# Selective scan of a four-layer hybrid: three of four state groups turned by TensorE, four direct pairs spread over a step, loads in another order

## The chip, the cores and the metric

The kernel runs as one program on the 8 cores of one Trainium2 chip. Cores 0 to 3 work on the first image, cores 4 to 7 on the second. The four cores of an image split some later stages between them, but each of them does the whole of the first layer for its image, so the part of the kernel that this document is about is the same work on all eight cores. The metric is the device time of the slowest core, in microseconds (us).

## The reference, cut to what matters

The reference is a stack of four layers on an image batch of 2 x 64 x 64 x 128 floats. Only the first layer is touched by the change; its core is a selective scan in four directions over the L = 4096 pixels, with 256 channels and 16 states for each channel:

```python
xc = silu(conv(xi) + conv_b)                     # (b, 256, 64, 64)
x_flat = xc.reshape(b, d, L)                     # rows
x_t = transpose(xc, (0, 1, 3, 2)).reshape(b, d, L)   # columns
xs = concat([x_hwwh, flip(x_hwwh)])              # K = 4 directions
x_dbl = einsum('bkdl,kcd->bkcl', xs, x_proj_w)   # 8 + 16 + 16 rows
dts, Bs, Cs = split(x_dbl, [8, 24])
delta = softplus(einsum('bkrl,kdr->bkdl', dts, dt_w) + dt_bias)
for each pixel:                                  # h: (b, 4, 256, 16)
    h = exp(delta * A) * h + (delta * x) * B
    y = sum over the 16 states of h * C
y = y + Ds * xs                                  # then the four directions are added
```

## The kernel before, in words

`scan_layer` runs, for its image, `conv_branch` (the convolution, whose result `xc` stays in SBUF), `selective_scan` and `gated_output`. The change is in the first two.

`selective_scan` cuts each of the four directions into CB = 8 pieces of CH = 512 pixels, which makes T = 32 steps. With the partitions as 4 states x 32 channels, the 256 channels x 16 states are 32 tiles of 128 x 512. Two tiles (f = 0, 1) make a pair, so each step has 16 pairs, n = 0 to 15. A pair is one group of four states and one quad `q` of channel blocks. What each engine does for a pair:

- ScalarE (`@block.scalar`, L936) takes exp(delta * A) of both tiles into a ring of four tiles `da`: two in PSUM for even pairs (`ps_da`), two in SBUF for odd ones (`da_sb`). It then saves the last column of the pair before as the start of the next step (`save`, L895).
- The inflow delta * x * B of a pair is made in one of two ways. For the 8 odd pairs it is *turned*: ScalarE multiplies u = delta * x, with pixels on partitions, by B into `ub` (`scale_turned`, L884, 16 instructions for a group of states), and TensorE transposes `ub` into PSUM `ps_inflow` (`turn`, L716). For the 8 even pairs it is *direct*: one multiplication of the replicated `u_rep` by `b_rep` into the tile `h` itself (`scale_direct`, L640), five times a step on GpSimd (`POOL_N`) and three times on VectorE.
- VectorE runs the recurrence of both tiles with two scan instructions (L1027), which read `da`, the start and the inflow and write `h`, a ring of HR = 8 pairs.
- GpSimd multiplies `h` by C in place (L1057).
- TensorE sums the four states of `h` into the accumulator `ps_y` (`add_y`, L733), LAG = 3 pairs behind in its own order.

Beside the pairs each step prepares the next ones: ScalarE and VectorE compute softplus in pieces (L805 to L839, and L977 to L994, five VectorE instructions for each half, at n = 2 and 7), TensorE projects (L656), expands dt (L676) and turns u (L689). At n = 3 (`PUT`) ScalarE copies the finished `ps_y` into `y` (`put_y`, L900); only then does TensorE start the sum of the next step with an identity multiplication by `y` (L728). Each engine works off its instructions in the order in which its block writes them; semaphores couple the engines.

SyncE (`@block.sync`) issues all loads of a step from one queue: the projected rows go to DRAM (`store_rows`), come back broadcast as `b_rep` (one load for each half of the step) and `c_rep` (one for each group), and `delta` and `u` are replicated over the partitions as `d_rep` and `u_rep` (`xt<-poly` in the profile), quad by quad in turn, four DMAs each.

The lines

```python
POOL_N = (2, 4, 6, 10, 14)
...
def is_turned(n):
    return n % KINDS == 1
...
act.wait_ge(scanned, 2 * x + 2)          # save
pool.wait_ge(state_saved, x + 1)         # the multiplication by C
```

set which pairs are direct, and couple ScalarE and GpSimd to each scan.

## Time and profile before

| what | us |
|---|---|
| median of 3 runs | 3130.12 |
| lowest and highest of them | 3125.85, 3202.1 |
| the profiled execution itself | 3122.62 |
| its span on the slowest core (core 0) | 3120.8 |
| spans of the other cores | 3094.6 to 3116.6 |

The profiled execution's time is what its runs are compared by; the span is from the first to the last instruction on its slowest core, 1.8 us less. The trace is of core 0. "Busy" of an engine is the time in which at least one of its instructions was running; records of neighbouring instructions overlap by some 0.05 to 0.1 us, so the sum over groups of instructions is above the engine's busy time, and the distance between two starts is the better price of an instruction.

### The profile page before, as it was taken

The page shows a single profiled execution, that of the slowest core. Times are in us where ns is not written, and L with a number is a line of the kernel's source. Part 1 is how long each engine was busy: PE and PEld are TensorE (multiplying, and loading weights), DVE is VectorE, ACT ScalarE, POOL GpSimd, SP SyncE. Part 2 cuts the span into 40 slices and gives each one's busy share as a digit, 9 for nine tenths or more (in the row PEclk, how much of TensorE's full clock was granted, in tenths as well). Part 3 has the DMA queues.
Part 4 walks back from the last instruction along what each step waited for, and adds up shares of the span by engine and source line. Part 5 has one row for each costly group of instructions (what it writes and reads, how often), then busy time and mean ns, then how long its engine had stood idle before and what let it go on. Part 6 is the DMA issues. An engine that isn't in the chain of part 4 may idle for free. (4 is left out here: it accounts for less than half of the span.)

```text
span 3120.8 us, 42511 instructions; the slowest of 8 cores (3094.6 to 3120.8 us)
## 1 busy us (share of the span) xinstructions
PE 2376.4 (76%) x13857; PEld 1218.6 (39%) x13857; DVE 2490.0 (80%) x2828; ACT 2248.4 (72%) x4231; POOL 2014.3 (65%) x937
## 2 busy tenths in 40 slices
PE   6667767768777767777776666776999999977766
PEld 3222222222222222222222222343799999943223
DVE  6778999999999999899999996774566666568883
ACT  2278787878888887888877775366466776659993
POOL 3269999999999999999999887000466555400001
PEclk9777887888888887888888878998999999989997
DMA  6053444535344443535344342003344444100000
GB/s 201 38 125 93 112 114 97 123 81 131 95 116 110 103 120 90 129 86 128 98 112 111 79 115 58 18 1 81 90 83 86 86 86 86 35 13 1 1 1 7
DMA packets 145021, 260.56 MB, mean 83 GB/s; under 512 B 22664, under 2 KB 81688, under 8 KB 143264
## 3 DMA queue, kind: packets, MB, share of 16 engines
q1 hardware_dynamic: 144800, 257.85, 34.8%
q8 instruction: 110, 1.80, 0.3%
q14 instruction: 111, 0.91, 0.1%
HBM read 112.40 MB, written 11.14 MB: 40 GB/s over the span
## 5 line engine op out<-in xcount | busy, mean ns | idle before, releaser
L1057 POOL TENSOR_TENSOR h<-h,c_rep 128x1024 f32<-128x1024 f32 x512 | 1200.4, 2370 | 105.6 <-ACT state L895 105.4
L1027 DVE TENSOR_TENSOR_SCAN h<-da_sb,state,ps_inflow 128x512 f32<-128x512 f32 x448 | 546.1, 1259 | 59.3 <-issue 32.3
L733 PE MATMUL ps_y<-h,common_sb 128*32 128x512 f32 x2048 | 576.0, 737 | 17.2 <-POOL h L1057 17.2
L1027 DVE TENSOR_TENSOR_SCAN h<-ps_da,state,h 128x512 f32<-128x512 f32 x448 | 547.0, 1262 | 40.4 <-issue 34.4
L716 PE MATMUL ps_inflow<-common_sb,ub_tok 128*128 128x128 f32 x2048 | 378.6, 328 | 260.5 <-DVE h L1027 259.4
L640 POOL TENSOR_TENSOR h<-xt,b_rep 128x1024 f32<-128x1024 f32 x160 | 461.7, 2885 | 69.5 <-DMA xt<-poly 67.4
L716 PEld LDWEIGHTS ps_inflow<-common_sb,ub_tok 128*128 128x128 f32 x2048 | 267.5, 165 | 566.4 <-DVE h L1027 305.4
L2044 DVE TENSOR_TENSOR z_lo<-s_ps_z,z_hi 128x512 fp32r<-128x512 f32 x512 | 318.0, 684 | 196.0 <-ACT z_hi L2015 196.0
L884 ACT ACTIVATE ub_tok<-u_rows,b_tok 128x256 f32<-128x256 f32 x1024 | 452.1, 497 | 3.9 <-ACT u_rows L846 0.4
L2015 ACT ACTIVATE z_hi<-s_ps_z 128x512 fp32r<-128x512 f32 x512 | 265.0, 604 | 156.5 <-PE s_ps_z L1960 156.5
L2052 POOL TENSOR_TENSOR x_lo<-x_in,x_hi 128x512 fp32r<-128x512 f32 x32 | 41.2, 1287 | 464.7 <-ACT x_hi L2000 464.7
L895 ACT ACTIVATE state<-h 128x2 f32<-128x2 f32 x512 | 102.6, 200 | 328.8 <-DVE h L1027 327.6
L936 ACT ACTIVATE da_sb<-d_rep,neg_a 128x512 f32<-128x512 f32 x512 | 338.6, 710 | 0.0
L936 ACT ACTIVATE ps_da<-d_rep,neg_a 128x512 f32<-128x512 f32 x512 | 330.7, 680 | 0.0
L1981 PE MATMUL s_ps_o<-z_hi,m_hi 128*128 128x256 f32 x1024 | 303.2, 296 | 0.2 <-DVE z_lo L2044 0.2
L1982 PE MATMUL s_ps_o<-z_lo,m_hi 128*128 128x256 f32 x1024 | 289.8, 283 | 0.0
L1983 PE MATMUL s_ps_o<-z_hi,m_lo 128*128 128x256 f32 x1024 | 289.1, 282 | 0.0
L2620 POOL TENSOR_TENSOR gpart<-glate 128x256 f32<-128x256 f32 x8 | 5.8, 725 | 398.1 <-ACT glate L2575 397.7
L2269 ACT ACTIVATE th<-th 128x4096 f32<-128x4096 f32 (+3 forms) x80 | 235.9, 3022 | 7.5 <-DVE th L2324 7.5
L2324 DVE TENSOR_SCALAR th<-g_rep,f_bias 128x1024 f32<-128x1024 f32 (+7 forms) x320 | 188.6, 655 | 41.9 <-PE ps_s L2303 41.5
L640 DVE TENSOR_TENSOR h<-xt,b_rep 128x1024 f32<-128x1024 f32 x96 | 200.0, 2083 | 7.6 <-DMA xt<-poly 7.6
L1981 PEld LDWEIGHTS s_ps_o<-z_hi,m_hi 128*128 128x128 f32 x1024 | 195.5, 191 | 17.2 <-DVE z_lo L2044 0.4
(354 smaller groups left out, 4042.1 us busy)
## 6 DMA issues: line engine op xcount, KB each, us to landing
d_rep<-delta SPq DMA_DIRECT2D x512, 128.0 KB, 3.1
xt<-poly SPq DMA_DIRECT2D x512, 128.0 KB, 3.0
c_rep<-staged_bc SPq DMA_DIRECT2D x128, 256.0 KB
phi_in<-phi_table SPq DMA_DIRECT2D x128, 256.0 KB, 6.0
b_rep<-staged_bc SPq DMA_DIRECT2D x64, 256.0 KB
x_in<-x_rows SPq DMA_DIRECT2D x128, 64.0 KB, 5.9
xt<-in_x_cm_dram SPq DMA_DIRECT2D x8, 512.0 KB, 7.9
m_plus<-in_m_plus_dram SPq DMA_DIRECT2D x4, 1024.0 KB, 6.1
```

The lines of the kernel that those rows point to most:

```text
L640: return eng.tensor_tensor(h[x % HR][:, :, :], u_rep[:, q], halves(b_rep[:, hf, :], 2), ALU.mult)
L716: mm = pe.transpose(ps_r[f][:, i * P:(i + 1) * P], ub[hf][:, i, f * QUADS + q, :], identity)
L733: pe.matmul(ps_y[part * DB:(part + 1) * DB, f, :], cm("sum4"), h[x % HR][:, f, :], start=False, stop=(n >= PAIRS - KINDS * QUADS + KINDS * ...
L884: ins = act.activation(ub[hf][:, i, :, part * DB:(part + 1) * DB], u_tok[:, i, :].rearrange("p (g c) -> p g c", c=DB), ACT.Copy, scale=b_t ...
L936: act.activation(da[v % RING][:, :], d_rep[:, q, f, :], ACT.Exp, scale=neg_a[:, t // CB, f, n:n + 1]).then_inc(da_ready, 1)
L1027: dve.tensor_tensor_scan(h[x % HR][:, f, order], da[v % RING][:, order], inflow, start, ALU.mult, ALU.add).then_inc(scanned, 1)
L1057: pool.tensor_tensor(h[x % HR][:, :, :], h[x % HR][:, :, :], halves(c_rep[:, g, :], 2), ALU.mult).then_inc(hc_ready, 1)
L1981: pe.matmul(out, hi, z, start=(kh == 0 and k == 0 and kind == 0), stop=False)
L1982: pe.matmul(out, hi, rest, start=False, stop=False)
L1983: mm = pe.matmul(out, lo, z, start=False, stop=(kh == 1 and k == KH - 1 and kind == 1))
L2015: act.activation(columns_of(z_hi, c, tile).bitcast(R32), bank(c, tile), ACT.Copy).then_inc(z_rounded, 1)
L2044: dve.tensor_tensor(columns_of(z_lo, c, tile).bitcast(R32), bank(c, tile), columns_of(z_hi, c, tile), ALU.subtract).then_inc(z_split, 1)
```

## The change

`GROUP` and `QUAD` are tables that say which pair stands at place n of a step. Pairs 0, 4, 8 and 12 are direct, all of state group 0; the other twelve are turned, groups 1, 2 and 3 one after the other. Direct inflow goes into two tiles `direct` of its own and is multiplied by GpSimd alone, four pairs ahead (`POOL_LEAD`); VectorE has none of it left. The decay of direct pairs goes to `ps_even`, that of turned ones to four SBUF tiles. The turned inflow alternates between two pairs of PSUM banks. GpSimd now saves the state (a copy of 128 x 2 before its multiplication by C), no longer ScalarE. The ring `h` is 6 pairs, `LAG` 4, `PUT` 5. `conv_branch` stores `xc` to DRAM, by rows as it is made and once more by columns, so `xc` leaves SBUF; each step loads its piece twice (`xc_weigh` for VectorE and for the start of y, `xc_project` for the projection). For the first 8 steps the sum in `ps_y` starts from `skip` x `xc_weigh`, so the pass that filled `y` before the scan is gone. SyncE's order is: c of group 1, all of u, b, `xc_weigh`, all of d, `xc_project`, c of groups 0, 2, 3.

```diff
-POOL_N = (2, 4, 6, 10, 14)
+DIRECT_N = (0, 4, 8, 12)
...
-HR = 8
...
-LAG = 3
-PUT = 3
+HR = 6
+LAG = 4
+PUT = 5
...
+                def keep(c):
+
+                    act.wait_ge(half_done, 2 * c + 2)
+                    act.dma_start(xc_maps[0][:, :, c * CH:(c + 1) * CH],
+                                  xc[:, :, c * ROWS:(c + 1) * ROWS, :].rearrange("p f h w -> p f (h w)")).then_inc(rows_kept, 16)
+                    act.activation(xc_cols[:, :, :, c * ROWS:(c + 1) * ROWS].rearrange("p f w h -> p f h w"),
+                                   xc[:, :, c * ROWS:(c + 1) * ROWS, :], ACT.Copy).then_inc(cols_ready, 1)
...
                         if n == 0:
                         if t:
                             pe.wait_ge(y_added, t)
-                        else:
-                            pe.wait_ge(y_started, 1 + CB)
                         for half in range(2):
-                            pe.matmul(ps_y[:, half, :], identity, piece(y, t, half), start=True, stop=False)
+                            if t < CB:
+                                pe.wait_ge(skip_ready, 3)
+                                pe.wait_ge(weigh_loaded[t % 2], 16 * (t // 2 + 1))
+                                mm = pe.matmul(ps_y[:, half, :], skip[:, half, :], xw[t % 2][:, half, :], start=True, stop=False)
+                            else:
+                                mm = pe.matmul(ps_y[:, half, :], identity, piece(y, t, half), start=True, stop=False)
...
+                            if is_turned(n):
+                                if turned_before(t, n) >= 2:
+                                    act.wait_ge(scanned, 2 * two_turned_back(x) + f + 1)
+                            elif x >= 2:
+                                act.wait_ge(scanned, 2 * (x - 2) + f + 1)
...
-                        if x:
-                            save(x - 1)
...
-                        if n < NEXT:
-                            scale_turned(t, 1, part_of(QN * TILES, n, NEXT))
...
+                        if n < 10:
+                            scale_turned(t, 2 + n // 5, part_of(QN * TILES, n % 5, 5))
+                        elif n >= 11 and t + 1 < T:
...
+                            scale_turned(t + 1, 1, part_of(QN * TILES, n - 11, 5))
...
-                        if n + 1 < PAIRS:
-                            scale(t, n + 1)
-                        elif t + 1 < T:
-                            scale(t + 1, 0)
...
+                        pool.wait_ge(scanned, 2 * x + 2)
+                        pool.tensor_copy(state[:, :, n:n + 1], h[x % HR][:, :, last:last + 1]).then_inc(state_saved, 1)
                         later, nn = divmod(n + POOL_LEAD, PAIRS)
...
+                        if nn in DIRECT_N and t + later < T:
+                            scale_direct(t + later, nn)
                         pool.wait_ge(c_loaded[g], 16 * (t + 1))
                         pool.wait_ge(state_saved, x + 1)
...
-                    load_b(t, 0)
-                    for g in range(KINDS):
-                        load_c(t, g)
+                    load_c(t, 1)
                     for q in range(QUADS):
-                        sp.wait_ge(delta_ready, 2 * t + 2)
-                        if t:
-                            sp.wait_ge(da_ready, 2 * ((t - 1) * PAIRS + HALF + KINDS * (q + 1)))
-                        replicate(d_rep, delta, q, d_loaded)
                         sp.wait_ge(u_ready, 2 * t + 2)
                         if t:
-                            wait_direct(sp, t - 1, HALF + KINDS * q)
+                            sp.wait_ge(dbx_ready, direct_before(t - 1, DIRECT_N[q] + 1))
                         replicate(u_rep, u, q, u_loaded)
-                    load_b(t, 1)
-                    for g in range(KINDS, NG):
+                    load_b(t)
+                    if t + 1 < T and t:
+                        load_weigh(t + 1)
+                    sp.wait_ge(delta_ready, 2 * t + 2)
+                    for q in range(QUADS):
+                        if t:
+                            sp.wait_ge(da_ready, 2 * ((t - 1) * PAIRS + last_of(QUAD, q) + 1))
+                        replicate(d_rep, delta, q, d_loaded)
+                    if t + 3 < T:
+                        load_project(t + 3)
+                    for g in (0, 2, 3):
                         load_c(t, g)
```

GpSimd's order from the first pairs of the second step on (`h0` to `h7` are the ring, `xt` is `u_rep`), before:

```order
L1057 TENSOR_TENSOR h5<-h5,c_rep 128x1024
L640 TENSOR_TENSOR h2<-xt,b_rep 128x1024
L1057 TENSOR_TENSOR h6<-h6,c_rep 128x1024
L1057 TENSOR_TENSOR h7<-h7,c_rep 128x1024
L640 TENSOR_TENSOR h4<-xt,b_rep 128x1024
L1057 TENSOR_TENSOR h0<-h0,c_rep 128x1024
L1057 TENSOR_TENSOR h1<-h1,c_rep 128x1024
```

and in the changed kernel:

```order
L1054 COPY state<-h0 128x2
L1046 TENSOR_TENSOR direct0<-xt,b_rep 128x1024
L1060 TENSOR_TENSOR h0<-h0,c_rep 128x1024
L1054 COPY state<-h1 128x2
L1060 TENSOR_TENSOR h1<-h1,c_rep 128x1024
L1054 COPY state<-h2 128x2
L1060 TENSOR_TENSOR h2<-h2,c_rep 128x1024
L1054 COPY state<-h3 128x2
L1060 TENSOR_TENSOR h3<-h3,c_rep 128x1024
L1054 COPY state<-h4 128x2
L1046 TENSOR_TENSOR direct1<-xt,b_rep 128x1024
```

A copy now stands before each multiplication by C, and one direct multiplication stands with each fourth pair, where there were five in a step, unevenly.

TensorE's order around the start of the sum for the second step (L728 in the kernel before, L745 in the changed one; L676 and L692 expand dt, L716 and L732 turn an inflow, L733 and L753 sum a pair), before:

```order
L716 MATMUL ps_inflow0<-common_sb,ub_tok0 128x128 x4
L716 MATMUL ps_inflow1<-common_sb,ub_tok0 128x128 x4
L733 MATMUL ps_y<-h7,common_sb 32x512 x2
L728 MATMUL ps_y<-y_b0,common_sb 128x512 x2
L733 MATMUL ps_y<-h0,common_sb 32x512 x2
L676 MATMUL ps_p<-xd_rows,dt_w 128x512
L716 MATMUL ps_inflow0<-common_sb,ub_tok0 128x128 x4
L716 MATMUL ps_inflow1<-common_sb,ub_tok0 128x128 x4
```

and in the changed kernel:

```order
L732 MATMUL ps_odd0<-common_sb,ub_tok1 128x128 x4
L732 MATMUL ps_odd1<-common_sb,ub_tok1 128x128 x4
L745 MATMUL ps_y<-xc_weigh1,skip_diag 128x512 x2
L753 MATMUL ps_y<-h4,common_sb 32x512 x2
L692 MATMUL ps_p<-xd_rows,dt_w 128x512
L732 MATMUL ps_even0<-common_sb,ub_tok2 128x128 x4
L732 MATMUL ps_even1<-common_sb,ub_tok2 128x128 x4
```

The row of starting, adding, expanding and turning is the same; the pair whose inflow is turned behind it is n = 5 before and n = 6 now, while the copy on ScalarE that releases it moved from n = 3 to n = 5.

## Rows read from the trace of the kernel before

**Rows 1.** Busy time of each engine (us, instructions) in the scan and inside it.

```profile
178.10:1925.60 1747.50, 1251.53 (x4806) 448.69 (x4806) 1618.26 (x1429) 1396.57 (x3063) 1639.85 (x669) 0.82 0.44 106
400.00:1700.00 1300.00, 946.87 (x3628) 334.76 (x3628) 1204.59 (x1075) 1055.07 (x2314) 1230.63 (x503) 0.83 0.45 108
```

**Rows 2.** Groups of GpSimd, 400 to 1700 us: busy us, mean ns, idle before.

```profile
L1057 POOL TENSOR_TENSOR h<-h,c_rep 128x1024 f32<-128x1024 f32 x383 | 896.7, 2366 | 67.5 <-ACT state L895 67.3
L640 POOL TENSOR_TENSOR h<-xt,b_rep 128x1024 f32<-128x1024 f32 x120 | 349.8, 2915 | 1.9 <-ACT state L895 1.7 <-issue 0.2
```

**Rows 3.** GpSimd in order of time: start, us, xcount, idle before it.

```profile
1035.69 9.32 POOL L1057 TENSOR_TENSOR h<-h,c_rep 128x1024 f32<-128x1024 f32 x4
1044.98 3.33 POOL L640 TENSOR_TENSOR h<-xt,b_rep 128x1024 f32<-128x1024 f32 x1
...
1052.91 2.35 POOL L640 TENSOR_TENSOR h<-xt,b_rep 128x1024 f32<-128x1024 f32 x1
```

**Rows 4.** Groups of VectorE, 400 to 1700 us.

```profile
L1027 DVE TENSOR_TENSOR_SCAN h<-da_sb,state,ps_inflow 128x512 f32<-128x512 f32 x333 | 406.0, 1259 | 44.2 <-issue 24.4 <-ACT da_sb L936 19.7
L640 DVE TENSOR_TENSOR h<-xt,b_rep 128x1024 f32<-128x1024 f32 x72 | 141.6, 1967 | 0.0
...
L994 DVE TENSOR_TENSOR poly<-ps_p,xc_b 128x512 f32<-128x512 f32 x48 | 42.1, 877 | 1.7
```

**Rows 5.** Groups of ScalarE, 400 to 1700 us.

```profile
L884 ACT ACTIVATE ub_tok<-u_rows,b_tok 128x256 f32<-128x256 f32 x762 | 336.7, 497 | 2.7
...
L895 ACT ACTIVATE state<-h 128x2 f32<-128x2 f32 x382 | 76.4, 200 | 229.4 <-DVE h L1027 229.0
```

**Rows 6.** ScalarE, 1889 to 1892 us, in order of time.

```profile
1889.21 0.19 ACT L895 ACTIVATE state<-h 128x2 f32<-128x2 f32 x1
1889.31 0.89 ACT L884 ACTIVATE ub_tok<-u_rows,b_tok 128x256 f32<-128x256 f32 x2
...
1890.11 1.32 ACT L936 ACTIVATE da_sb<-d_rep,neg_a 128x512 f32<-128x512 f32 x2
...
1891.34 0.21 ACT L895 ACTIVATE state<-h 128x2 f32<-128x2 f32 x1
```

**Rows 7.** One hand-over of `ps_y`, all engines, in order of time.

```profile
1002.84 1.91 ACT L900 ACTIVATE y_b<-ps_y 128x1024 f32<-128x1024 f32 x1
...
1004.55 0.87 ACT L884 ACTIVATE ub_tok<-u_rows,b_tok 128x256 f32<-128x256 f32 x2
...
1004.80 3.68 PE L728 MATMUL ps_y<-y_b,common_sb 128*128 128x512 f32 x4 [3.39 <-ACT y_b L900]
...
1009.44 0.57 ACT L839 ACTIVATE delta<-ps_p 128x512 f32<-128x512 f32 x1
...
1010.12 1.09 PE L676 MATMUL ps_p<-xd_rows,dt_w 8*128 8x512 f32 x2
...
1011.14 1.09 PE L716 MATMUL ps_inflow<-common_sb,ub_tok 128*128 128x128 f32 x8
```

**Rows 8.** Short GpSimd instructions elsewhere in the program.

```profile
L2620 POOL TENSOR_TENSOR gpart<-glate 128x256 f32<-128x256 f32 x8 | 5.8, 725 | 398.1 <-ACT glate L2575 397.7
L2621 POOL TENSOR_TENSOR gpart<-gpart 128x128 f32<-128x128 f32 x8 | 3.6, 456 | 0.6
...
L2877 POOL MEMSET const-float32-1.0<- 128x1 f32 x1 | 0.1, 100 | 0.0
```

**Rows 9.** Start of the scan, in order of time.

```profile
160.41 2.52 SPq L1087 DMA_DIRECT2D d_rep<-delta  x4
...
177.34 1.29 ACT L936 ACTIVATE ps_da<-d_rep,neg_a 128x512 f32<-128x512 f32 x2
...
180.92 2.35 POOL L1057 TENSOR_TENSOR h<-h,c_rep 128x1024 f32<-128x1024 f32 x1 [0.80 <-ACT state L895]
```

**Rows 10.** DMA issues on the page: xcount, KB each, us from issue to landing (median).

```profile
d_rep<-delta SPq DMA_DIRECT2D x512, 128.0 KB, 3.1
...
phi_in<-phi_table SPq DMA_DIRECT2D x128, 256.0 KB, 6.0
```

More of the change, by code:

```diff
@@ L558, in selective_scan @@
         u_tok = p.sb("u_rows", [P, TILES, 2 * P])
-        ub = [p.sb(f"ub_tok{s}", [P, TILES, BLOCKS, QN * DB]) for s in range(2)]
+        ub = [None] + [p.sb(f"ub_tok{g}", [P, TILES, BLOCKS, QN * DB]) for g in range(1, NG)]
+        xw = [p.sb(f"xc_weigh{s}", [P, 2, CH]) for s in range(2)]
+        xp = p.sb("xc_project", [P, 2, CH])
+        skip = p.sb("skip_diag", [P, 2, P])
         d_rep = p.sb("d_rep", [P, QUADS, 2, CH])
@@ L562, in selective_scan @@
         c_rep = p.sb("c_rep", [P, NG, CH])
-        b_rep = p.sb("b_rep", [P, 2, CH])
+        b_rep = p.sb("b_rep", [P, CH])
         h = [p.sb(f"h{s}", [P, 2, CH]) for s in range(HR)]
+        direct = [p.sb(f"direct{s}", [P, 2, CH]) for s in range(2)]
         state = p.sb("state", [P, 2, PAIRS])
@@ L582, in selective_scan @@
         c_loaded = [p.sem(f"c_loaded{g}") for g in range(NG)]
-        b_loaded = [p.sem(f"b_loaded{g}") for g in range(2)]
+        b_loaded = p.sem("b_loaded")
         T = KD * CB
@@ L733, in add_y @@
                         pe.matmul(ps_y[part * DB:(part + 1) * DB, f, :], cm("sum4"), h[x % HR][:, f, :],
[L734 to L746 removed]
+                                  start=False, stop=(n == last_of(QUAD, q))).then_inc(y_summed, 1)
                 project(0)
@@ L964, in _ @@
                 dve.wait_ge(d_ready, 1)
-                dve.tensor_scalar(y[:, 0], xc[:, 0], d_sum[:, 0:1], None, ALU.mult).then_inc(y_started, 1)
-                for c in range(CB):
-                    dve.wait_ge(high_turned, c + 1)
-                    dve.tensor_scalar(y[:, 1, c * ROWS:(c + 1) * ROWS, :],
-                                      ps_y[:, c % 2, :].rearrange("p (h w) -> p h w", w=WW), d_sum[:, 1:2], None,
-                                      ALU.mult).then_inc(y_started, 1)
+                dve.tensor_scalar(skip[:, 0, :], identity, d_sum[:, 0:1], None, ALU.mult).then_inc(skip_ready, 1)
+                for side in range(2):
+                    dve.tensor_scalar(skip[:, 1, side * (P // 2):(side + 1) * (P // 2)],
+                                      identity[:, (1 - side) * (P // 2):(2 - side) * (P // 2)], d_sum[:, 1:2], None,
+                                      ALU.mult).then_inc(skip_ready, 1)
                 def small_or_log(t, half):
@@ L1017, in scan @@
                             dve.wait_ge(turned, 2 * turned_before(t, n) + f + 1)
-                            inflow = ps_r[f][:, order]
+                            inflow = inflow_bank(n, f)[:, order]
                         else:
-                            inflow = h[x % HR][:, f, order]
+                            inflow = direct[direct_before(t, n) % 2][:, f, order]
                         if x >= HR:
@@ L1026, in scan @@
                             start = state[:, f, n:n + 1]
-                        dve.tensor_tensor_scan(h[x % HR][:, f, order], da[v % RING][:, order], inflow, start,
+                        dve.tensor_tensor_scan(h[x % HR][:, f, order], decay(t, n, f)[:, order], inflow, start,
                                                ALU.mult, ALU.add).then_inc(scanned, 1)
@@ L2790, in scan_layer @@
 def scan_layer(nc, cm, wd, d, at, xt, gscale, gshift, chosen):
[L2792 removed]
+    staged = {"rows": nc.dram_tensor("staged_bc", [2, 2 * NS, CH], F32).ap(),
+              "xc": nc.dram_tensor("staged_xc", [2, P, 2, L], F32).ap()}
     with ExitStack() as ctx:
```

261 lines of the change are left out of this document (135 added, 126 removed).

## The prediction

> **What bounds the kernel now.** I read the engines' busy time first, over the whole scan and over a stretch inside it. The window that the first scan opens and the last one closes is 178.1 to 1925.6 us, 1747.5 of the span of 3120.8; over 32 steps that is 54.6 us a step. In 400 to 1700 us GpSimd is busy 1230.6 of 1300 (95%), VectorE 1204.6 (93%), ScalarE 1055.1 (81%), TensorE 946.9 (73%) [rows 1]. The stretch holds 383 multiplications by C, 16 to a step, so 23.94 steps of 54.3 us [rows 2]. Per step the busy times are then GpSimd 51.4, VectorE 50.3, ScalarE 44.1, TensorE 39.6 us. Two engines are nearly full, and the step is 2.9 us longer than the fuller of them.
>
> Next the groups by form. GpSimd's idle time, 67.5 + 1.9 = 69.4 us or 2.9 a step, ends almost wholly with ScalarE's copy of the state (67.3), a small instruction that ScalarE writes behind its two exponentials and that waits for the scan itself [rows 2]. That copy makes ScalarE idle 229.4 us, 9.6 a step [rows 5]: ScalarE may not run ahead of VectorE by more than about a pair. So the kernel is held by GpSimd, with VectorE close behind and a tight chain scan, copy, multiplication.
>
> A multiplication by C takes 9.32 / 4 = 2.33 us when four stand in a row. A direct one takes 2.35 alone and 3.33 to 3.36 in most cases (mean 2.92), where VectorE makes one of its own at the same time, which takes 1.97 us there [rows 2 to 4].
>
> **The change part by part, per step.**
>
> *VectorE.* It loses three direct multiplications of 1.97 us: 50.3 - 5.9 = 44.4 us [rows 1, 4]. The 32 scans (1.26 us each) and the ten instructions of softplus stay. It stops being a bound; what it saves is worth nothing by itself.
>
> *GpSimd.* It had 16 x 2.33 + 5 x 2.92 = 51.9 us by these durations (51.4 by busy time). Now it has 16 x 2.33 = 37.3 and 4 direct ones. With no direct multiplication on VectorE beside them I price those at the undisturbed 2.35: 9.4. Together 46.7; if they kept the mean of 2.92 it would be 49.0. What it gets are 16 copies of 128 x 2 with a wait for each copy before the multiplication. The trace has no such copy on GpSimd. From below: a memset of one element takes 0.10 us. From above: a 128 x 128 instruction takes 0.456, and the dependent one idles 0.6 / 8 = 0.075 before it, 0.53 in all. Between: 128 x 256 takes 0.725 and 128 x 128 takes 0.456, so a two-input instruction with nothing in it would take 0.19, and with the wait 0.26 [rows 8]. I take 0.26, as a copy of two elements is nearest to that: 16 x 0.26 = 4.2, GpSimd 50.9 us (48.3 with 0.10, 55.2 with 0.53).
>
> [...]
>
> *ScalarE.* It loses 16 state copies. One is followed by the next instruction after 0.10 us (1889.21 to 1889.31), so 1.6 us of work. It gains the third turned group, 16 more `ub` instructions of (1890.11 - 1889.31) / 2 = 0.40 us: 6.4. Its exponentials are as many (a pair 1.23 us) [rows 6]. ScalarE 44.1 - 1.6 + 6.4 = 48.9 us. What counts more is what it no longer waits for: 9.6 us a step of idle time go with the copies. It may now be two turned pairs ahead of VectorE, and the work has room.
>
> *TensorE.* Four more turned pairs of 1.09 us (a pair is the 8 matmuls of the last row), at most twice that at the lower clock: 39.6 + 4.4 = 44 us, or 48 [rows 7]. It is no bound in sum, but every pair but four now waits for a turn that stands in its order.
>
> *The hand-over of y.* This is the chain that I expect to count. When ScalarE has copied `ps_y`, TensorE starts the new sum, adds pair 0, expands dt and turns the next inflow. ScalarE's next instruction starts at 1004.55, and dt is expanded at 1010.12 + 1.09 = 1011.21, 6.7 us later [rows 7]. The order of the changed kernel has the same row of work. In that time ScalarE has three `ub` (1.2), the copy of delta (0.5), a pair of exponentials (1.23) and three `ub` (1.2), 4.1 us, and then needs the expanded dt for relu. It waits 2.5 us (0 if TensorE runs faster here, 4 if the sum of pair 0 waits for GpSimd), with the exponentials of pair 7 queued behind. Before, the state copies between hid it. ScalarE's own round is thus 48.9 + 2.5 = 51.4 us. VectorE, which needs the inflow of pair 6 out of the same chain, waits about 4 us there and has 9.9 to spare.
>
> *Where the rounds meet.* GpSimd's 50.9 and ScalarE's 51.4 are close together, coupled through six buffers of `h` instead of eight. The excess over the fullest engine was 2.9 before, mostly the state copy's chain, which is gone. I take half, 1.3 to 1.4: a step of 52.7 us. The ends are 50.9 (nothing lost, the copy of delta hidden) and 55.7.
>
> *Before and after the loop.* The pass that fills y goes, but `xc` must be stored and loaded first; I set these against each other, 5 us either way. The first exponential started at 177.34 although its `d_rep` was issued from 160.41 [rows 9]. Four such DMAs take 2.5 us to issue, so 16 of u put d back by 10 us, to 171, and landing takes 3.1 more [rows 10]: still in time. But c of group 0 now stands behind all of d: 171 + 10 = 181 plus a landing of 3 to 6 us, where GpSimd's first multiplication by C began at 180.9 [rows 9, 10]. That is 5 us, and I carry it: +5 (0 to +12). The last scans are off GpSimd's path as before.
>
> *Sum.* 3122.6 (the profiled execution's own time, 1.8 over its span) + 5 - 32 x (54.3 - 52.7) = 3122.6 + 5 - 51.2 = 3076.4 us. The median of the runs is 7.5 above the profiled execution, the lowest run 3.2; the forecast is put at 3078 us, 1.7% under the median. A step of p us gives about 1390 + 32 p by the same sum.
>
> **The rivals.**
>
> *A: the engines run free.* If the wait for the expanded dt is short, or the copies on GpSimd cost only 0.10 to 0.2 us, nothing but 50 to 51 us of work is left: 1390 + 32 x 50.5 = 3006 us. For it: two of three tight couplings are gone, and the direct multiplications, evenly spread, need no buffer of `h`. Against: two engines at 97% or more of a step have never been seen in this trace.
>
> *B: no change.* The hand-over costs 4 us and more, since it releases one pair later relative to the first inflow that needs it, and ScalarE's round is 53.4 to 54.6. The time is 3099 to 3137 us, around 3120. For it: TensorE is idle 3.4 us before it starts the sum and is slow just behind (3.68 us for four matmuls) [rows 7]. Against: ScalarE had idle time enough before, so no such wait is seen.
>
> *C: slower, by GpSimd's copies.* If one costs as much as a 128 x 128 instruction with its wait, 0.53 us, GpSimd has 55.2 us of work, and with 0.5 to 1 us lost a step is 56 us: 3182 us. It decides from a copy of 0.43 us on (46.7 + 16 x 0.43 + 0.9 = 54.5). For it: GpSimd is the fullest engine, and 16 waits in a chain are added to just that one. Against: the small ones in the trace that need no second input take 0.10.
>
> *D: the loads come late.* b stands behind all sixteen DMAs of u: 16 x 0.63 = 10.1 us to issue, 0.6 for its own, and 3.1 to 6.0 us to land, 14 to 17 us after u is ready [rows 9, 10]. Then come the direct multiplication of the next step's pair 0 (2.35), ScalarE's and VectorE's way from pair 0 to the next u, 9 / 16 x 48.9 = 27.5 with 2.5 of waiting, a scan pair of 2.5, five instructions of at most 0.88 (4.4), less the two pairs (6.1) that ScalarE is ahead [rows 4, 6]. The round is 47 to 50 us, hidden under 51.4. It decides if b lands 20 us after u or later, which needs a crowded queue (1 MB more is loaded a step); at 23 us the step is 56 us, 3182 us.
>
> The Trainium skill (DMA: Bandwidth & Descriptors, Anatomy of one DMA) prices a transfer at about 2.0 us and its bytes at 436 GB/s, by which b's 256 KB would land in 2.6 us; it is stated there for GpSimd's path, and by it D would be further off still. The row of 128 KB shows 3.1 us, against 2.3 by that rule, so the rule is on the low side here [rows 10].
>
> **How the numbers follow.** The forecast (a step of 51.6 to 53.4 us, 3041 to 3099) gets 0.42, A 0.17, B 0.23, C 0.10, D 0.08. About 2% is what a measurement of this kernel can tell from no change; 2% under the median is 3067.5 us, a step of 52.4. Faster by over 2% are A and a little under half of the forecast: 0.37. Slower by over 2% (above 3193, a step of 56.3) are the upper parts of C and D, as their prices are open upwards: 0.11. Within 2%: the rest, 0.52. The range, 3012 to 3145 us, leaves out the end of A and most of C and D.
>
> **What would show it.** Right: a step of 52 to 53.5 us between equal scans; VectorE busy 44 to 45 a step with longer waits; GpSimd still the fullest, direct multiplications all at 2.35 and a copy with its gap at 0.2 to 0.3; in each step a wait of ScalarE before relu at n = 6 of 2 to 3 us that TensorE's expansion ends, and one of VectorE for the inflow of pair 6; first multiplication by C about 5 us later. Wrong: copies of 0.4 us or more; GpSimd waiting for b or c (D); direct multiplications still at 3.3 (the contention was not VectorE's multiplication); no wait at the hand-over; or a change outside of 130 to 1930 us.

## The result

The changed kernel takes 3195.9 us in its profiled execution (before: 3122.6). Its ratio to the kernel before is 1.0206, 95% interval 1.0165 to 1.0248: slower by about 2%, clear of no change, though whether by more than 2% the interval leaves open. It is outside of the forecast's range of 3012 to 3145 us. In some executions one die runs at a lower clock; the ratios here leave those out, and in the four profiles that fell into one (e1, e5, e7, e11) the steps of all eight cores still agree within 1.2%.

First the windows of the changed kernel on its slowest core, core 4: the inner stretch, then the whole scan, to be read against [rows 1].

```profile
400.00:1700.00 1300.00, 944.09 (x4210) 393.41 (x4209) 1021.50 (x961) 1118.34 (x2217) 1119.17 (x823) 0.83 0.49 117
189.70:1998.70 1809.00, 1311.83 (x5826) 547.14 (x5826) 1424.49 (x1334) 1548.98 (x3063) 1557.63 (x1145) 0.83 0.49 115
```

The scan lasts 1809.0 us instead of 1747.5, 56.5 us a step instead of 54.6, and begins 11.6 us later (189.7 against 178.1). That is 61.5 + 11.6 = 73.1 us, the whole difference of the two executions (73.3). No engine is near full any more: VectorE (third pair of numbers) has 1021.5 of 1300, ScalarE 1118.3, GpSimd 1119.2. All three wait. TensorE's granted clock is 0.83 in the inner stretch in both kernels, so the clock is not the cause.

The cores differ a little. So below a step is always (start of the last scan + 2.5 us - start of the first) / 32, as a mean over the eight cores of the profiled execution: 54.44 before, 56.29 after. The first scan starts at 174.0 and 187.6 in that mean.

The groups of the changed kernel in 400 to 1700 us that stand for [rows 2, 4, 5], GpSimd first:

```profile
L1060 POOL TENSOR_TENSOR h<-h,c_rep 128x1024 f32<-128x1024 f32 x366 | 864.4, 2362 | 71.5 <-DMA c_rep<-staged_bc 31.5 <-POOL state L1054 0.4
L1046 POOL TENSOR_TENSOR direct<-xt,b_rep 128x1024 f32<-128x1024 f32 x92 | 216.8, 2357 | 109.4 <-DMA b_rep<-staged_bc 99.4 <-DVE h L1024 10.0
L1054 POOL COPY state<-h 128x2 f32<-128x2 f32 x365 | 69.3, 190 | 0.0
...
L941 ACT ACTIVATE ps_even<-d_rep,neg_a 128x512 f32<-128x512 f32 x182 | 117.9, 682 | 95.7 <-DMA d_rep<-delta 95.7
L814 ACT ACTIVATE relu<-ps_p,wa_sb 128x512 f32<-128x512 f32 x45 | 30.6, 680 | 52.8 <-PE ps_p L692 52.8
```

In each row the words behind the second bar say what ended the idle time. The stretch holds 366 / 16 = 22.9 steps. GpSimd waits 4.3 us a step for B and 1.4 for C (31.5 us; the rest of the 71.5 is the short gap between a copy and the multiplication behind it); ScalarE waits 4.2 for the replicas of delta (`ps_even` is the exponential of a direct pair, and pair 0 is one) and 2.3 for the expanded dt. Before, GpSimd waited for no load in this stretch, and ScalarE only 10.3 us, for replicas of u. The copy row has no idle time, and the direct row has 10.0 us that a scan ends (0.4 a step): GpSimd hardly ever waits for a scan.

The load queue over one round (start, us for issuing, xcount):

```profile
1013.93 10.12 SPq L1112 DMA_DIRECT2D xt<-poly  x16
1024.09 0.58 SPq L1073 DMA_DIRECT2D b_rep<-staged_bc  x1
1024.72 0.59 SPq L1093 DMA_DIRECT2D xc_weigh<-staged_xc  x1
1025.41 11.59 SPq L1112 DMA_DIRECT2D d_rep<-delta  x16
1037.04 0.59 SPq L1101 DMA_DIRECT2D xc_project<-staged_xc  x1
1037.67 5.11 SPq L1073 DMA_DIRECT2D c_rep<-staged_bc  x3
...
1069.89 1.20 SPq L1112 DMA_DIRECT2D xt<-poly  x2
```

What waits for it, GpSimd and ScalarE in order of time:

```profile
1022.86 2.37 POOL L1060 TENSOR_TENSOR h<-h,c_rep 128x1024 f32<-128x1024 f32 x1
1025.17 0.19 POOL L1054 COPY state<-h 128x2 f32<-128x2 f32 x1
1029.70 2.34 POOL L1046 TENSOR_TENSOR direct<-xt,b_rep 128x1024 f32<-128x1024 f32 x1 [4.35 <-DMA b_rep<-staged_bc]
1032.01 2.35 POOL L1060 TENSOR_TENSOR h<-h,c_rep 128x1024 f32<-128x1024 f32 x1
1034.30 0.18 POOL L1054 COPY state<-h 128x2 f32<-128x2 f32 x1
1034.63 2.35 POOL L1060 TENSOR_TENSOR h<-h,c_rep 128x1024 f32<-128x1024 f32 x1
...
1035.05 1.30 ACT L941 ACTIVATE ps_even<-d_rep,neg_a 128x512 f32<-128x512 f32 x2 [3.28 <-DMA d_rep<-delta]
```

One way around this step leads over delta: from the first replica of u (1013.93) to the exponential of pair 0, which waits 3.28 us for delta, is 21.1 us, and from there to the next replica of u (1069.89) 34.8 us, together 56.0. Another leads over B: the direct multiplication starts 15.8 us after u begins, when B has landed, and GpSimd loses 4.35 us, since the C multiplications of the last four pairs of this step and all of the next are queued behind that direct one. That both waits are there does not say what each is worth; the experiments do. The queue is not held by issuing alone. The windows of its burst have the DMA engines (last two numbers: busy share, GB/s) nearly full:

```profile
1014.00:1024.00 10.00, 8.80 (x48) 4.12 (x50) 10.00 (x9) 8.82 (x17) 9.56 (x8) 1.00 0.84 184
1024.00:1037.00 13.00, 9.30 (x41) 3.74 (x40) 7.81 (x7) 9.72 (x21) 8.51 (x7) 0.77 0.93 206
```

So half a megabyte put into this burst should cost about 2.5 us for what comes behind it, an estimate (0.5 MB / 206 GB/s). The landing times on the page of the profile, against [rows 10], point the same way:

```profile
xt<-poly SPq DMA_DIRECT2D x512, 128.0 KB, 2.4
d_rep<-delta SPq DMA_DIRECT2D x512, 128.0 KB, 5.9
...
xc_weigh<-staged_xc SPq DMA_DIRECT2D x32, 512.0 KB, 8.4
xc_project<-staged_xc SPq DMA_DIRECT2D x30, 512.0 KB, 7.5
```

A replica of delta lands in 5.9 us, not 3.1; one of u, at the head of the burst, in 2.4. The rule in the Trainium skill (DMA: Bandwidth & Descriptors, Anatomy of one DMA) is about 2.0 us and the bytes at 436 GB/s, stated there for GpSimd's path; as an estimate it gives 2.3 us for a replica and 3.2 for 512 KB. The row of u agrees with it. Those of delta and `xc`, behind u in the burst, are more than twice that, so there the measurement decides.

The start: ScalarE's store of the column map, the first projection on TensorE, and GpSimd's first C multiplication, to be read against [rows 9].

```profile
129.05 0.35 ACTq L551 DMA_DIRECT2D staged_xc<-y_b  x1
129.97 2.06 SPq L1093 DMA_DIRECT2D xc_weigh<-staged_xc  x2
...
145.80 3.63 PE L672 MATMUL ps_u<-xc_weigh,xproj_sb 128*40 128x512 f32 x4 [27.29 <-DMA xc_weigh<-staged_xc]
...
192.15 0.19 POOL L1054 COPY state<-h 128x2 f32<-128x2 f32 x1 [2.44 <-DVE h L1024]
192.29 2.36 POOL L1046 TENSOR_TENSOR direct<-xt,b_rep 128x1024 f32<-128x1024 f32 x1
...
199.43 2.36 POOL L1060 TENSOR_TENSOR h<-h,c_rep 128x1024 f32<-128x1024 f32 x1 [4.78 <-DMA c_rep<-staged_bc]
```

The 4 MB store is issued 0.9 us ahead of the first load of `xc`, which then takes 15.8 us to be used.

### The profile page after: what moved, and what is told of

The parts are those of the page before. It is cut to its first block and busy times, and to the rows that moved or that the text cites. A ratio compares the mean times of both kernels' runs of the same rounds, so it can differ in the third digit from the quotient of the medians.

```text
span 3194.1 us, 44939 instructions; the slowest of 8 cores (3170.4 to 3194.1 us)
## 1 busy us (share of the span) xinstructions
PE 2427.9 (76%) x14849; PEld 1314.1 (41%) x14849; DVE 2286.4 (72%) x2726; ACT 2415.2 (76%) x4239; POOL 1934.1 (61%) x1417
## 5 line engine op out<-in xcount | busy, mean ns | idle before, releaser
L892 ACT ACTIVATE ub_tok<-u_rows,b_tok 128x256 f32<-128x256 f32 x1536 | 661.0, 499 | 3.6
L1024 DVE TENSOR_TENSOR_SCAN h<-da_sb,state,ps_odd 128x512 f32<-128x512 f32 x448 | 546.4, 1261 | 66.2 <-ACT da_sb L941 42.7
L753 PE MATMUL ps_y<-h,common_sb 128*32 128x512 f32 x2048 | 535.2, 691 | 67.1 <-POOL h L1060 66.8
L941 ACT ACTIVATE da_sb<-d_rep,neg_a 128x512 f32<-128x512 f32 x768 | 512.8, 714 | 37.9 <-DVE h L1024 37.9
L732 PE MATMUL ps_odd<-common_sb,ub_tok 128*128 128x128 f32 x2048 | 339.9, 305 | 140.7 <-DVE h L1024 134.7
L1046 POOL TENSOR_TENSOR direct<-xt,b_rep 128x1024 f32<-128x1024 f32 x128 | 301.6, 2356 | 228.9 <-DMA b_rep<-staged_bc 218.8
L732 PEld LDWEIGHTS ps_odd<-common_sb,ub_tok 128*128 128x128 f32 x2048 | 246.5, 154 | 341.8 <-DVE h L1024 273.4
L1024 DVE TENSOR_TENSOR_SCAN h<-ps_even,state,direct 128x512 f32<-128x512 f32 x224 | 274.2, 1265 | 148.6 <-issue 101.8
L1024 DVE TENSOR_TENSOR_SCAN h<-da_sb,state,ps_even 128x512 f32<-128x512 f32 x224 | 273.6, 1262 | 111.7 <-PE ps_even L732 102.9
L941 ACT ACTIVATE ps_even<-d_rep,neg_a 128x512 f32<-128x512 f32 x256 | 166.0, 682 | 133.8 <-DMA d_rep<-delta 130.9
L732 PE MATMUL ps_even<-common_sb,ub_tok 128*128 128x128 f32 x1024 | 179.6, 314 | 73.9 <-DVE h L1024 71.4
L732 PEld LDWEIGHTS ps_even<-common_sb,ub_tok 128*128 128x128 f32 x1024 | 124.0, 156 | 222.5 <-DVE h L1024 187.5
```

Of the source, the lines that this page charges most:

```text
L732: mm = pe.transpose(inflow_bank(n, f)[:, i * P:(i + 1) * P], ub[g][:, i, f * QUADS + q, :], identity)
L753: pe.matmul(ps_y[part * DB:(part + 1) * DB, f, :], cm("sum4"), h[x % HR][:, f, :], start=False, stop=(n == last_of(QUAD, q))).then_inc(y_s ...
L892: ins = act.activation(ub[g][:, i, :, part * DB:(part + 1) * DB], u_tok[:, i, :].rearrange("p (g c) -> p g c", c=DB), ACT.Copy, scale=b_to ...
L941: act.activation(decay(t, n, f)[:, :], d_rep[:, q, f, :], ACT.Exp, scale=neg_a[:, t // CB, f, GROUP[n] * QUADS + q:GROUP[n] * QUADS + q + ...
L1024: dve.tensor_tensor_scan(h[x % HR][:, f, order], decay(t, n, f)[:, order], inflow, start, ALU.mult, ALU.add).then_inc(scanned, 1)
L1046: pool.tensor_tensor(direct[v % 2][:, :, :], u_rep[:, q], halves(b_rep[:, :], 2), ALU.mult).then_inc(dbx_ready, 1)
```

## The experiments

All start from the changed kernel. The steps, first scans (mean of the cores) and ratios to the kernel before:

| kernel | what differs | step | first scan | ratio, 95% interval |
|---|---|---|---|---|
| before | | 54.44 | 174.0 | |
| changed | | 56.29 | 187.6 | 1.0206 (1.0165 to 1.0248) |
| e1_weigh_first | xc load before the burst | 55.38 | 191.4 | 1.0141 (1.0021 to 1.0261) |
| e2_b_early | B behind the first quad of u | 55.47 | 186.0 | one time only, 3171.3 us |
| e3_d0_early | delta's first quad before u's third | 56.26 | 189.0 | 1.0216 (1.0141 to 1.0291) |
| e4_all_early | the three together | 52.47 | 186.8 | 0.9809 (0.9713 to 0.9906) |
| e11_b_and_d0 | e4 without e1's move | 54.65 | 184.7 | 1.0067 (1.0018 to 1.0116) |
| e12_handover_alone | expansion of dt earlier | 55.79 | 188.0 | 1.0216 (1.0121 to 1.0311) |
| e5_handover | e4 and that | 52.07 | 185.7 | 0.9754 (0.9710 to 0.9797) |
| e6_cols_later | e4, store later | 52.46 | 174.4 | 0.9765 (0.9727 to 0.9802) |
| e7_project_last | e4, projection's load last | 52.24 | 188.2 | 0.9768 (0.9710 to 0.9826) |
| e8_save_on_act | e4, copies on ScalarE | 57.67 | 186.5 | 1.0322 (1.0276 to 1.0368) |
| e9_c0_before_d3 | e4, e5, e6, C before delta's last quad | 54.37 | 175.3 | 0.9946 (0.9913 to 0.9979) |
| e10_copy_ahead | e9, copy a pair ahead | 56.80 | 173.4 | 1.0195 (1.0133 to 1.0257) |
| e13_three_together | e4, e5, e6 and e7 | 51.55 | 173.0 | 0.9693 (0.9625 to 0.9760) |
| e14_log_in_u | e13, logarithm in u | 51.57 | 173.3 | 0.9655 (0.9625 to 0.9686) |
| e15_log_in_u_c0 | e9, logarithm in u | 51.49 | 176.3 | 0.9665 (0.9617 to 0.9712) |
| e16_log_in_u_c0_ahead | e15, copy a pair ahead | 51.78 | 172.0 | 0.9730 (0.9681 to 0.9778) |

### One load at a time, then all three

In SyncE's list for a step (`e1`: the first piece alone; `e2`: the second; `e3`: the third, with delta's other quads behind; `e4`: all):

```diff
+                    if t + 1 < T and t:
+                        load_weigh(t + 1)
                     for q in range(QUADS):
...
                         replicate(u_rep, u, q, u_loaded)
+                        if q == 0:
+                            load_b(t)
+                        if q == 1:
+                            sp.wait_ge(delta_ready, 2 * t + 2)
...
+                            replicate(d_rep, delta, 0, d_loaded)
-                    load_b(t)
-                    if t + 1 < T and t:
-                        load_weigh(t + 1)
```

> Edit: the load of xc_weigh (512 KB) is issued before the 16 DMAs of u, not between b and d; nothing else. Theory d (a step is as long as the round from u ready over the 16 DMAs of u, b, xc_weigh and the first quad of d to the first exponential of the next step; ScalarE idles 95.7 us before ps_even in 400 to 1700 us, 4.2 a step): 512 KB at the 200 to 230 GB/s of that stretch are 2.2 to 2.6 us less in front of d, so ScalarE's idle before ps_even falls to 1.5 to 2 us a step, a step goes from 56.5 to about 54.2 us and the time to about 3120. Theory b (GpSimd's wait for b sets the step, 4.3 us a step): b is issued before xc_weigh in both orders, so nothing changes by more than 0.5 us a step, 3180 to 3200. Theory h (hand-over of y and ScalarE's work alone): no change either.

> Edit: b is loaded behind the first quad of u instead of behind all four. Theory d: GpSimd's idle before its direct multiplications (99.4 us in 400 to 1700) goes nearly to 0, but d comes no earlier; step 56 to 57 us, time within 15 us of the changed kernel's 3196. Theory b: the step falls by most of 4.3 us, to 52 to 53 us, time 3060 to 3090.

> Edit: the first quad of d is loaded between the second and the third quad of u; b and all else stay where they are, so b is issued 2.5 us later than in the changed kernel. Theory d: ScalarE's idle before ps_even goes to 0; b now lands about 18.5 us after u is ready, so GpSimd's direct multiplication of pair 0 ends about where d landed before, and the step is 53.5 to 55 us, time 3100 to 3150. Theory b: slower by up to 2.5 us a step, 3200 to 3275. Theory h: no change.

> Edit: all three, order xc_weigh, u0, b, u1, d0, u2, u3, d1, d2, d3. Theory d and theory b both: no engine waits for a load at a step's start; what is left is the forecast's step of 51.5 to 53 us (ScalarE's 48.9 us of work, 2.3 us of waiting for the expanded dt; GpSimd's 51.5), time 3035 to 3095. Theory h: the step stays near 56 us. It also tells whether the rest of the prediction holds once the loads are out of the way.

None of the three alone is the cause: they take 0.9, 0.8 and 0.0 us off a step. Together they take off 3.8, and the step, 52.47, is then close to the 52.7 of the forecast; e4 still loads the 1 MB a step that the change added, so it is the loads' places in the queue that the change lost by. GpSimd's rows show how one wait is handed to the next. With B early (400 to 1700 us):

```profile
L1060 POOL TENSOR_TENSOR h<-h,c_rep 128x1024 f32<-128x1024 f32 x372 | 879.0, 2363 | 150.1 <-DMA c_rep<-staged_bc 109.4 <-POOL state L1054 0.4
L1046 POOL TENSOR_TENSOR direct<-xt,b_rep 128x1024 f32<-128x1024 f32 x93 | 219.6, 2361 | 0.5 <-DMA b_rep<-staged_bc 0.2 <-POOL state L1054 0.2
```

B's wait is gone and C's is 4.7 us a step. With delta's first quad early (e3), ScalarE's pair 0 waits for nothing. In its place the exponentials of later pairs wait 1.4 us a step for delta, and the logarithm of the next step, which overwrites delta and therefore needs its last replica landed, 2.8; together that is the 4.2 of before. B also goes out 2.5 us later in e3, and GpSimd's wait for it is 5.8 us a step (133.2 us in 22.9), so e3 did not test delta by itself:

```profile
L941 ACT ACTIVATE da_sb<-d_rep,neg_a 128x512 f32<-128x512 f32 x546 | 364.9, 715 | 55.0 <-DMA d_rep<-delta 32.6 <-DVE h L1024 22.5
L941 ACT ACTIVATE ps_even<-d_rep,neg_a 128x512 f32<-128x512 f32 x182 | 117.7, 681 | 0.0
...
L834 ACT ACTIVATE delta<-ps_p 128x512 f32<-128x512 f32 x46 | 27.5, 598 | 64.0 <-DMA d_rep<-delta 63.2
```

With all three (e4), what is left is C:

```profile
L1060 POOL TENSOR_TENSOR h<-h,c_rep 128x1024 f32<-128x1024 f32 x394 | 931.5, 2364 | 96.5 <-DMA c_rep<-staged_bc 53.3 <-POOL state L1054 0.4
L1046 POOL TENSOR_TENSOR direct<-xt,b_rep 128x1024 f32<-128x1024 f32 x98 | 231.6, 2363 | 0.0
L1054 POOL COPY state<-h 128x2 f32<-128x2 f32 x393 | 75.0, 191 | 0.0
```

GpSimd now never stands still except for C (2.2 us a step): its own work, 50.7 us as worked out below, and that wait fill its step.

Two of the three moves, without the load of `xc` moved out of the burst:

> The changed kernel with two of the three moves of e4_all_early: B behind the first quad of u, the first quad of delta before the third of u, but the 512 KB of xc again behind u and B. Theory L (one round of loads: whatever stands in front of the first C group and of delta's quads delays them, 0.5 MB is 2.5 us): GpSimd's wait for c_rep is 4.5 us a step instead of 2.1, step 54.5 to 55.3, 60 to 90 us more than e4_all_early (near 3135 to 3155). Rival: the wait for xc_weigh or for b and delta alone counted, so step 52.5 to 53 and 3070 to 3085.

The step is 54.65, as theory L has it, and GpSimd waits 4.0 us a step for C (95.4 us in 23.75), a little less than its 4.5: 512 KB in front of delta and C are worth 2.2 us a step.

### The hand-over, the store, the last load, the copies

```diff
-                    if n == 5 and t + 1 < T:
-                        expand_dt(t + 1, 1)
...
+                        if n == LAG and t + 1 < T:
+                            expand_dt(t + 1, 1)
                         if n >= LAG:
                             add_y(t, n - LAG)
...
+                        if n == PUT and t + 1 < T:
+                            copy_delta(t + 1, 0)
                         if n == PUT and t:
                             put_y(t - 1)
```

> The changed kernel with nothing but the second half's expansion of dt ahead of the first sum of the new step, and the copy of delta's first half ahead of put_y. ScalarE's wait of 2.3 us a step goes, the one the forecast had put into ScalarE's sum. Theory G (GpSimd's own 50.8 and its waits for B and C set the step): no change, step 56.0 to 56.5, within 15 us of the changed kernel. Rival: ScalarE's sum sets it, and the step falls by 2 to 2.3 us, 65 to 75 us less.

> The kernel with all three loads early (e4_all_early), plus: the second half's expansion of dt on TensorE ahead of the first sum of the new step instead of behind it, and ScalarE's copy of the first half of delta ahead of put_y. In e4_all_early, ScalarE waits 2.1 us a step for that expansion (relu behind put_y). Theory H (ScalarE bounds the step by itself): the relu wait goes, step 52.6 to 50.5, about 67 us less (near 3016 if e4 is at 3083). Rival G (GpSimd bounds it as well: 12 C mults and 4 more at 2.31, 16 copies with their wait at 0.34, 4 direct mults at 2.35 make 51.8 a step): step 51.8 to 52.2, 13 to 26 us less, and the wait reappears as ScalarE waiting for scans or VectorE's wait for h. Rival N: nothing, since put_y starts one copy (0.8 us) later and TensorE's sums wait for it.

The step falls by 0.5 us in the changed kernel, a little more than theory G's "no change", and by 0.4 in e4, where the rival G had 0.4 to 0.8. But the wait of 2.1 to 2.3 us a step, the one that the forecast had added to ScalarE's round, did not simply go. In e12 (400 to 1700 us):

```profile
L814 ACT ACTIVATE relu<-ps_p,wa_sb 128x512 f32<-128x512 f32 x46 | 31.1, 676 | 0.0
...
L848 ACT ACTIVATE delta<-ps_p 128x512 f32<-128x512 f32 x46 | 27.5, 597 | 40.5 <-DVE poly L998 38.3
```

The copy of delta, moved forward by the same edit, now waits for VectorE, 1.8 us a step where it had waited 0.1. What ScalarE waits in these two places fell by only 0.7 us a step, and by 0.6 from e4 to e5. So the two runs show that this edit is worth half a microsecond. They do not show what the full 2.3 us would be worth, nor that it stood in the shadow of GpSimd.

```diff
-                act.dma_start(xc_maps[1]... xc_cols ...)
...
                 copy_rows(0)
+                act.dma_start(xc_maps[1]... y ...)
                 copy_b(0)
```

> The kernel with all three loads early, plus: the 4 MB store of the column map is issued by ScalarE in the scan's part, behind the first copy of rows, instead of at the end of the convolution, so that it no longer stands ahead of the first loads of xc. Theory S (the store delays the first load by 14 to 16 us and with it the whole scan): first projection some 8 to 14 us earlier, total 8 to 12 us less, step unchanged at 52.6. Rival: the store then collides with the first loads of u and delta, whose exponentials begin as late as before: 0 to -3 us.

(`y` is the buffer that `xc_cols` named.) The first scan comes 12.4 us earlier, with an equal step: what the forecast's term for the start had missed. The projection's row then reads:

```profile
136.86 3.63 PE L671 MATMUL ps_u<-xc_weigh,xproj_sb 128*40 128x512 f32 x4 [18.55 <-DMA xc_weigh<-staged_xc]
```

The next one only swaps two lines, `load_project(t + 3)` and the loop over the C groups.

> The kernel with all three loads early, plus: the load of xc for the projection three steps ahead comes behind the three C groups, not ahead of them. In e4_all_early GpSimd waits 2.2 us a step for the first C group. If these waits cost (GpSimd is the bound): step down by up to 1 us, 30 us less. If ScalarE is the bound and GpSimd's waits are slack: waits for c_rep fall to under 0.5 us a step and the time stays within 10 us of e4_all_early.

The wait for C fell only from 2.2 to 1.7 us a step (42.7 us in 24.75 steps), not to under 0.5: a miss. The load of group 0 stands behind all of delta, and half a megabyte less in front is not enough. The step fell by 0.2.

The copies of the state back on ScalarE (`save(x - 1)` behind each pair's exponentials, GpSimd's copy removed):

> The kernel with all three loads early, but with the sixteen state copies of a step back on ScalarE behind each pair's exponentials, as in the kernel before, each waiting for the scan of the pair before. If moving the copies was worth what was put on it (16 x 0.26 to 0.39 us with their wait on ScalarE): step 55 to 57, 75 to 140 us more than e4_all_early, so slower than the kernel before or level with it. If GpSimd bounds e4_all_early and ScalarE has slack: within 30 us.

It is 5.2 us a step, above the upper end expected. ScalarE's row again has the wait that the change removed ([rows 5]), 5.4 us a step:

```profile
L903 ACT ACTIVATE state<-h 128x2 f32<-128x2 f32 x358 | 71.6, 200 | 120.1 <-DVE h L1034 120.1
```

So with the loads early, moving the copies is worth more than the 1.9 us a step that the whole change lost.

### C before delta's last quad: a miss, and its cause

```diff
                     for q in range(1, QUADS):
+                        if q == 3:
+                            load_c(t, 0)
...
-                    for g in (0, 2, 3):
+                    for g in (2, 3):
```

> The three loads early (e4_all_early), with the expansion moved (e5_handover) and the column store later (e6_cols_later), plus: the load of the first C group stands before the last quad of delta instead of behind it and the xc load. Theory G (GpSimd bounds the step: 16 C mults with their copies at 2.64, 4 direct mults at 2.12 more each, 50.8 a step, plus what it waits for C, 1.4 to 2.1): the wait for c_rep goes and the step is 50.8 to 51.0, so with the earlier start (12 us) about 3005 to 3015. Theory A (ScalarE or VectorE bound it, and GpSimd's wait is slack): the step stays at 52.0 to 52.4 and the time at 3045 to 3052.

> As e9_c0_before_d3, plus: GpSimd copies the last state of pair n+1 before the C multiplication of pair n, so that the multiplication no longer waits for the copy just in front of it (0.34 us from copy to multiplication, 0.14 where another instruction stands between). Theory G: 12 to 16 times 0.2 us, 2.4 to 3.2 us a step off GpSimd; the next bound is ScalarE's 48.9 of work, so step 49.2 to 50.0, some 30 to 50 us less than e9. Rival: GpSimd now waits for VectorE's scan of the pair ahead (VectorE is not a pair ahead everywhere) and gives back half of it or more: step 50.3 to 50.8. If theory A is right: no change.

e9 came some 100 us above theory G's time and 65 above theory A's, and e10, expected below e9, came 75 us and more above it. In e9 ScalarE has a wait of 3.0 us a step in front of the logarithm that was 0.4 in e5:

```profile
L833 ACT ACTIVATE delta<-ps_p 128x512 f32<-128x512 f32 x48 | 28.7, 598 | 72.5 <-DMA d_rep<-delta 71.8
```

By the edit, the load of C may only be issued when GpSimd has done its 13th C multiplication of the step before, and delta's last quad stands behind it. The queue was not held by that, though. In e9 around this wait:

```profile
996.25 5.00 SPq L1114 DMA_DIRECT2D d_rep<-delta  x8
1001.29 0.58 SPq L1075 DMA_DIRECT2D c_rep<-staged_bc  x1
1001.91 2.41 SPq L1114 DMA_DIRECT2D d_rep<-delta  x4
...
1010.57 0.60 ACT L833 ACTIVATE delta<-ps_p 128x512 f32<-128x512 f32 x1 [3.84 <-DMA d_rep<-delta]
```

The load of C goes out 0.04 us after the third quad of delta, and from 400 to 1700 us the queue waits at its loads of B and C for GpSimd's C multiplications 6.2 us in all, 0.3 a step. What is late is the landing: delta's last quad is issued by 1004.32 and the logarithm, which reuses delta, starts at 1010.57, 6.2 us later, where a replica of delta lands in 3.1 us in the median of e9. The logarithm then delays the next u. That the 256 KB of C in front make the last quad slow is likely, but no run separates it from the `xc` and the other C loads issued just behind. With the copy a pair ahead (e10) the wait grew to 116.1 us, 5.1 a step; there the queue does stand, but at B: it waits 2.3 us a step for GpSimd's direct multiplication (52.1 us in 22.6 steps), and all behind it goes out later; at C and B together it waits another 1.0 for the multiplications by C. To test whether the reuse of delta is the price, the logarithm of the first half was written to a free half of u:

```diff
+        def log_of(half):
+            return delta[:, 1, :] if half else u[:, 1, :]
...
-                    act.activation(delta[:, half, :], ps_p[:, :], ACT.Ln, ...
+                    act.activation(log_of(half), ps_p[:, :], ACT.Ln, ...
```

Before that write it waits for the turned and loaded u, and the copy of delta, three pairs later, takes over the wait for delta's replicas.

> All three loads early, with the expansion moved, the column store later and the xc load of the projection behind the C groups. Base for the next ones. The three gave steps of 52.1, 52.5 and 52.2 alone (52.5 without them); together 51.8 to 52.1, and the scan starts 12 us earlier: 3035 to 3048. If something else closes the round at 52.5, 3055.

> As e13_three_together, plus: the logarithm of the first half goes to the half of u that is free then, and only the copy of delta, three pairs later, waits for the replicas of delta. Theory 1 (the reuse of delta closes the round also here): step down by 0.5 to 1.5 us. Theory 2 (GpSimd's 50.8 and 1.4 of waiting for C): no change, within 8 us of e13.

> As e9_c0_before_d3 (54.4 a step), but with the logarithm of the first half in u. Theory 1 for e9's loss: ScalarE's 3.0 us of waiting in front of the logarithm goes, and GpSimd waits less for C, so 50.8 to 51.5 a step, 3005 to 3030. Rival: the load of C in front of delta's last quad costs by itself, because it waits for GpSimd's 13th C multiplication and holds the queue; then ScalarE waits for delta's last quad at pair 11 of the order, or at the copy of delta, and the step stays above 53.5.

> As e15_log_in_u_c0, plus the state copy of pair n+1 ahead of the C multiplication of pair n (in e10_copy_ahead, with the delta wait in place, it made the step 2.4 us longer). If GpSimd is the bound in e15: 2.4 us a step off GpSimd, step 49.5 to 50.3, 20 to 40 us less than e15. If the copy's wait for VectorE's next scan is the price: step 1 to 2.5 us longer than e15, with GpSimd's idle time put down to h.

The same edit does nothing in e13 (51.55 to 51.57) and takes 2.9 us a step off e9 (54.37 to 51.49). So the reuse of delta was e9's price, and it does not bind e13; e15 has the order of loads of e9, condition and all, so a held queue is ruled out once more. e13 itself came 0.3 us below its expected span of steps: together its three edits take 0.9 us off e4, alone 0.4, 0.0 and 0.2. e16 shows that GpSimd's own work no longer sets the step: with 0.2 us less in front of its multiplications it waits for scans instead, 3.3 us a step, and the step is 0.3 longer:

```profile
L1066 POOL COPY state<-h 128x2 f32<-128x2 f32 x400 | 78.3, 196 | 83.7 <-DVE h L1037 83.7
```

e13, e14 and e15 are the fastest, at 0.9693, 0.9655 and 0.9665 of the kernel before, and their intervals overlap. What holds 51.5 us, whether ScalarE's round or the ring of `h`, was not separated.

## Why the prediction was wrong

- **The step that failed is the one on the loads, rival D.** It followed B alone, and found the round of 47 to 50 us hidden. The prediction worked out delta's place behind 16 loads of u for the start of the scan, where it was in time, and not for the steady round, where the burst begins only when u is ready. There the first quad of delta stands behind 2 MB of u, B and 512 KB of `xc`, 21.1 us from u to the exponential. The measured step is 56.3 us; with the three loads moved it is 52.5 (e4). GpSimd waiting for b or c was one of the prediction's own signs of being wrong, and it came.
- **Its closing of the round was too kind.** It took two pairs (6.1 us) off, since ScalarE is ahead. From the exponential of pair 0 to the next u the trace has 34.8 us where the prediction had 36.9 - 6.1 = 30.8; in this round ScalarE itself had waited 3.28 us for delta, so it had no such lead to give; that this is the difference is argued, not tested. With 21.1 that is the 56.0 measured, against its 47 to 50.
- **Its threshold was wrong for B as well.** B landed in 15.8 us, inside the predicted 14 to 17, and by the prediction it should have cost nothing below 20. GpSimd waited 4.3 us a step for it, and moving B alone (e2) took 0.8 us off the step, C taking over the wait. That a crowded queue would be needed was right, but the landing times were taken from the emptier one of before: delta's went from 3.1 to 5.9 us.
- **The start was mis-sized.** The term was +5 (0 to +12) for C plus 5 either way for storing `xc`. The first C multiplication came 18.5 us later on the slowest cores (180.92 on core 0 to 199.43 on core 4) and 20.0 in the mean of the eight, the first scan 13.6 in the mean; e6 gives 12.4 of it to the one 4 MB store.
- **GpSimd's sum was right.** From the rows above, a C multiplication is followed by the copy after 2.31 us (1022.86 to 1025.17) and the copy by the next one after 0.33 (1034.30 to 1034.63), by a direct one after 0.14 (192.15 to 192.29), and the direct one by the next after 2.31 (1029.70 to 1032.01): 16 x 2.31 + 12 x 0.33 + 4 x 0.14 + 4 x 2.31 = 50.7, forecast 50.9. The direct multiplications are at 2.36 us. That the 3.33 came from VectorE's multiplications fits the trace of before as well: from 400 to 1700 us all 68 that took over 3 us had one of VectorE's beside them for 0.9 to 1.2 us, and 48 of the other 52 had none. The sum had been called the smaller of two; in e4, with a wait for C, it fills the step.
- **ScalarE's and VectorE's sizes were right**, 1118.34 / 22.9 = 48.8 (forecast 48.9) and 44.6 (forecast 44.4), and so was the wait for the expanded dt, 2.3 of 2.5. Whether its place in the sum was right stays open: e12 and e5 took 0.4 to 0.5 us off a step, but most of the wait came back in front of the copy of delta.
- **The step of 52.7 is near what the kernel does when the loads are in time**, 52.47 in e4, and that is partly luck. The forecast made it of ScalarE's 51.4 and 1.3 of loss; in e4 GpSimd has 50.7 of work and waits 2.2 for C, and with less of that wait the step is 51.55 (e13). With the measured step of 56.3, the prediction's own line 1390 + 32 p gives 3192 us; the forecast lacked the loads, and D had been given 0.08 at 3182 us.

## What to carry to other kernels

When a change takes waits away from engines that feed each other in a round, go through every load of the steady round, not of the first one: when can its burst begin, what stands in front of each piece in bytes, and who needs it first. If several pieces of one queue are late, moving one of them shows little, as the next one takes over the wait; move all, then take them back one by one. Look also for where a wait goes when an edit removes it, before calling it worthless. And ask of a load not only who reads what it brings, but who overwrites what it reads: the logarithm that waited for delta's last replica cost 2.9 us a step, and with another target the same order of loads did not.

## What was not expected of the hardware

- A burst of loads with the DMA engines 84 to 93% busy moves 184 to 206 GB/s here. 128 KB at its head still land in 2.4 us; behind 2.75 MB they take 5.9 in place of 3.1, and 512 KB behind 2.25 MB take 8.4.
- One 4 MB store, issued 0.9 us before a 512 KB load on another queue, holds it back: the load is used 15.8 us after its issue, against 7.4 where the store is later (129.44 to 136.86).
- A GpSimd copy of 128 x 2 takes 0.19 us. The instruction behind it starts 0.33 us after the copy's start if it waits for the copy (1034.30 to 1034.63) and 0.14 if not (192.15 to 192.29).
